# Last stage of a graph and expert layer merged into the experts' stage, group by group

### What does this kernel compute?

```python
x = x + gnn(layernorm(x), ...)            # x1, the graph layer
# experts, on xm = layernorm(x1); E = 16, K = 2, F = 512
gate_logits = xm @ gate_w + gate_b
topk_vals, topk_idx = jax.lax.top_k(gate_logits, K)
topk_w = jax.nn.softmax(topk_vals, axis=-1)
h = jax.nn.relu(jnp.einsum('bsh,ehf->bsef', xm, w1) + b1)
expert_out = jnp.einsum('bsef,efh->bseh', h, w2) + b2
sel = jnp.take_along_axis(expert_out, topk_idx[:, :, :, None], axis=2)
y = xm + jnp.sum(topk_w[..., None] * sel, axis=2)
mu = jnp.mean(y, axis=-1, keepdims=True)
var = jnp.var(y, axis=-1, keepdims=True)
out = x1 + (y - mu) / jnp.sqrt(var + EPS) * gamma + beta
```

### What does the change do?

The last stage's function goes, and its work becomes part of the experts' stage. All loops over pages are written out. Group `g` of row tiles can only have rows in pages up to `7 g + 21` (`final_page`), so its inputs are loaded 5 pages behind that page, its gathers begin on GpSimd 5 pages behind it, and VectorE does its finishing in six parts, one a page, from 4 pages behind it; ScalarE issues its output store 11 pages behind. The seventh group's final page is the last page, 63. The output bias is added by VectorE as it takes a page's output out of PSUM, in ScalarE's place; the bias rows come behind the weights in each weight row, which grows from 2052 to 2308 values. Normalising takes two fused operations for each tile, with `beta` added to `x1` ahead of it. In a page's turn VectorE first copies the transposed rows of the next page, then does a part of a group, and then takes out the former page's output. The old code of both stages is cut from the diff; so are the unchanged bodies.

```diff
 EX, FF = 16, 512
-WROW = (2 * D * FF + FF) // P
+WROW = (2 * D * FF + FF) // P + D
...
-    SLOTS, TURN = 4, 4
-    assert MT % TURN == 0 and TURN % SLOTS == 0 and TURN % 2 == 0
+    SLOTS = 4
+    LATE = MT - GRP * NG - 1
+    AFTER_LOAD, AFTER_POOL, AFTER_DVE, AFTER_OUT = 5, 5, 4, 11
+    assert GRP * P * 2 == GRP * EXT and LATE == (EX * (EXT - 1)) // EXT - 1
...
+        e = ph.sb("e", [P, 2, GRP, 2, D])
+        xm = ph.sb("xm", [P, 2, GRP, D])
+        x1 = ph.sb("x1", [P, 2, GRP, D])
+        y = ph.sb("y", [P, 2, GRP, D])
+        vec = ph.sb("vec", [P, 2, D])
+        st = ph.sb("st", [P, GRP, 6])
+        mv = ph.sb("mv", [P, GRP, 2])
+        rs = ph.sb("rs", [P, GRP])
...
+        U0, B0, D0, O0 = 0, KC * FF, KC * FF + FC, KC * FF + FC + FC * D
+        tiles = range(GRP)
+        PARTS = [range(0, 4), range(4, GRP)]
+        def final_page(g):
+            return GRP * g + GRP + LATE
+        def group(g):
+            return slice(g * GRP, (g + 1) * GRP)
+        def page(ap, j):
+            return rows(ap)[:, j * HALVES:(j + 1) * HALVES, :]
         @block.sync
         def _(sp):
+            def load(g):
+                if g > 1:
+                    sp.wait_ge(in_f, g - 1)
+                sp.dma_start(xm[:, g % 2, :, :], rows(A["xm_d"])[:, group(g), :]).then_inc(xm_l[g % 2], 16)
+                sp.dma_start(x1[:, g % 2, :, :], rows(A["x1_d"])[:, group(g), :]).then_inc(x1_l[g % 2], 16)
+            for j in range(MT + 5):
+                if j < MT:
+                    if j >= SLOTS:
+                        sp.wait_ge(x_f, j - SLOTS + 1)
+                    sp.dma_start(xt[:, j % SLOTS, :, :], page(A["disp_d"], j)).then_inc(xl[j % SLOTS], 16)
+                s = j - 5
+                if s >= 0:
+                    sp.wait_ge(yo_r, s + 1)
+                    sp.dma_start(page(A["eout_d"], s), yo[:, s % 2, :, :]).then_inc(yw[s % 2], 16)
+                for g in range(NG):
+                    if j == final_page(g) + AFTER_LOAD:
+                        load(g)
 
         @block.gpsimd
         def _(pool):
+            def weights(j):
+                s = j % SLOTS
+                if j >= SLOTS:
+                    pool.wait_ge(w_f, j - SLOTS + 1)
+                ch.step(pool.tensor_copy(ids[:, s:s + 1], K.wrow[:, j:j + 1]))
+                pool.indirect_dma_start(w[:, s, :], None, A["wexp"], bass.IndirectOffsetOnAxis(ids[:, s:s + 1], 0)).then_inc(wg_[s], 16)
+            def gather(g, part):
+                if part[0] == 0:
+                    if g > 1:
+                        pool.wait_ge(in_f, g - 1)
+                    for p in range(2):
+                        pool.wait_ge(yw[p], 16 * len(range(p, final_page(g) + 1, 2)))
+                for k, q in part_of(part):
+                    pool.indirect_dma_start(e[:, g % 2, k, q, :], None, A["eout_d"][0:(final_page(g) + 1) * EXT, :],
+                                            bass.IndirectOffsetOnAxis(K.pos[:, q, g * GRP + k:g * GRP + k + 1], 0)).then_inc(eg[g % 2][k], 16)
+            def part_of(part):
+                return [(i // 2, i % 2) for i in part]
+            def deviation(g, h):
+                k = slice(PARTS[h][0], PARTS[h][-1] + 1)
+                pool.wait_ge(st_r, 2 * g + h + 1)
+                inverse_deviation(pool, ch, K, rs[:, k], mv[:, k, 1])
+                pool.sem_inc(rs_r, 1)
+            for j in range(MT):
+                weights(j)
+                for g in range(NG):
+                    at = j - final_page(g) - AFTER_POOL
+                    if 0 <= at < 4:
+                        gather(g, range(4 * at, min(4 * at + 4, 2 * GRP)))
+                    if at == 6:
+                        deviation(g, 0)
+                        deviation(g, 1)
+            g = NG - 2
+            done = MT - final_page(g) - AFTER_POOL
+            gather(g, range(4 * done, 2 * GRP))
+            deviation(g, 0)
+            deviation(g, 1)
+            gather(NG - 1, range(0, 2 * GRP))
+            deviation(NG - 1, 0)
+            deviation(NG - 1, 1)
         @block.tensor
         def _(pe):
+            def down(j):
+                c.wait(hT_r)
+                c.wait(op_f)
...
+            turned(0)
+            for j in range(MT):
+                if j + 1 < MT:
+                    turned(j + 1)
+                up(j)
+                if j:
+                    down(j - 1)
+            down(MT - 1)
         @block.scalar
         def _(act):
+            def store(g):
+                act.wait_ge(y_r, 2 * g + 2)
+                act.dma_start(rows(A["out"][0:(NT - 1) * P, :])[:, group(g), :], y[:, g % 2, :, :]).then_inc(y_w[g % 2], 16)
+            for j in range(MT):
+                act.wait_ge(hp_r, j + 1)
+                for m in range(FC):
+                    ch.mark(act.activation(hT[:, j % 2, m, :], hp[:, j % 2, m, :], ACT.Relu, bias=w[:, j % SLOTS, B0 + m:B0 + m + 1]))
+                ch.wait()
+                act.sem_inc(hT_r, 1)
+                for g in range(NG):
+                    if j == final_page(g) + AFTER_OUT:
+                        store(g)
+            store(NG - 2)
+            g, t0 = NG - 1, (NG - 1) * GRP
+            act.wait_ge(y_r, 2 * g + 1)
+            act.dma_start(rows(A["out"][t0 * P:(t0 + 4) * P, :]), y[:, g % 2, 0:4, :]).then_inc(y_w[g % 2], 16)
+            act.wait_ge(y_r, 2 * g + 2)
+            act.dma_start(rows(A["out"][(t0 + 4) * P:(NT - 1) * P, :]), y[:, g % 2, 4:GRP - 1, :]).then_inc(y_w[g % 2], 16)
+            act.dma_start(A["out"][(NT - 1) * P:N, :], y[0:NLAST, g % 2, GRP - 1, :]).then_inc(y_w[g % 2], 16)
+            act.wait_ge(y_w[0], 16 * (len(range(0, NG, 2)) + 2))
+            act.wait_ge(y_w[1], 16 * len(range(1, NG, 2)))
         @block.vector
         def _(dve):
+            def entered(j):
+                dve.wait_ge(tr_r, j + 1)
+                ch.step(dve.tensor_copy(xT[:, j % 2, :, :], tr[:, j % 2, :, :]))
+                dve.sem_inc(xT_r, 1)
+                dve.sem_inc(x_f, 1)
+            def left(j):
+                dve.wait_ge(op_r, j + 1)
+                if j > 1:
+                    dve.wait_ge(yw[j % 2], 16 * (j // 2))
+                ch.step(dve.tensor_tensor(yo[:, j % 2, :, :], op[:, j % 2, :, :],
+                                          w[:, j % SLOTS, O0:O0 + D].unsqueeze(1).to_broadcast([P, HALVES, D]), ALU.add))
+                dve.sem_inc(op_f, 1)
+                dve.sem_inc(w_f, 1)
+                dve.sem_inc(yo_r, 1)
+            def mixed(g, part):
+                if part[0] == 0:
+                    dve.wait_ge(xm_l[g % 2], 16 * (g // 2 + 1))
+                    if g > 1:
+                        dve.wait_ge(y_w[g % 2], 16 * (g // 2))
+                for k in part:
+                    dve.wait_ge(eg[g % 2][k], 32 * (g // 2 + 1))
+                    ch.step(dve.scalar_tensor_tensor(out=y[:, g % 2, k, :], in0=e[:, g % 2, k, 0, :], scalar=K.wts[:, 0, g * GRP + k:g * GRP + k + 1],
+                                                     in1=xm[:, g % 2, k, :], op0=ALU.mult, op1=ALU.add))
+                    ch.step(dve.scalar_tensor_tensor(out=y[:, g % 2, k, :], in0=e[:, g % 2, k, 1, :], scalar=K.wts[:, 1, g * GRP + k:g * GRP + k + 1],
+                                                     in1=y[:, g % 2, k, :], op0=ALU.mult, op1=ALU.add))
+            def carried(g):
+                if g == 0:
+                    dve.wait_ge(cl, 32)
+                dve.wait_ge(x1_l[g % 2], 16 * (g // 2 + 1))
+                ch.step(dve.tensor_tensor(x1[:, g % 2, :, :], x1[:, g % 2, :, :], vec[:, 1, :].unsqueeze(1).to_broadcast([P, GRP, D]), ALU.add))
+            def statistics(g, h):
+                if g:
+                    dve.wait_ge(rs_r, 2 * g)
+                for k in PARTS[h]:
+                    ch.mark(dve.bn_stats(st[:, k, :], y[:, g % 2, k, :]))
...
+                dve.sem_inc(st_r, 1)
+            def centred(g, h):
+                for k in PARTS[h]:
+                    ch.mark(dve.scalar_tensor_tensor(out=y[:, g % 2, k, :], in0=y[:, g % 2, k, :], scalar=mv[:, k, 0:1], in1=vec[:, 0, :],
+                                                     op0=ALU.subtract, op1=ALU.mult))
+                ch.wait()
+            def scaled(g, h):
+                dve.wait_ge(rs_r, 2 * g + h + 1)
+                for k in PARTS[h]:
+                    ch.mark(dve.scalar_tensor_tensor(out=y[:, g % 2, k, :], in0=y[:, g % 2, k, :], scalar=rs[:, k:k + 1], in1=x1[:, g % 2, k, :],
+                                                     op0=ALU.mult, op1=ALU.add))
+                ch.wait()
+                dve.sem_inc(y_r, 1)
+                if h:
+                    dve.sem_inc(in_f, 1)
+            def finish(g, at):
+                if at == 0:
+                    mixed(g, range(0, 2))
+                if at == 1:
+                    carried(g)
+                    mixed(g, range(2, 4))
+                if at == 2:
+                    mixed(g, range(4, GRP))
+                if at == 3:
```

(216 more changed lines are left out.)

### What did one profiled run look like?

The page is one execution under the profiler, slowest core; times in us unless marked ns, Lnnn a source line. Parts: engine busy times, 40 slices in busy tenths (PEclk is TensorE's granted clock), DMA queues, the critical chain, the costliest instruction groups (busy, mean ns, idle before and its releaser), DMA issues. The chain is left out here.

```text
span 3288.6 us, 36232 instructions
## 1 busy us (share of the span) xinstructions
PE 2418.6 (74%) x10113; PEld 1588.7 (48%) x10113; DVE 2295.9 (70%) x3322; ACT 1454.4 (44%) x3387; POOL 1863.6 (57%) x1620
## 2 busy tenths in 40 slices
PE   7876056728888888888888882788894799999431
PEld 6732022314444444444444441556663688888210
DVE  8777358859999999999999993799974010011466
ACT  2386045536666666666666651344441122222100
POOL 5487622237877877877788773566755111111463
PEclk8888577869999999999999996889886899999655
DMA  5361433356777677677677675223323566665452
GB/s 183 110 249 14 175 106 116 136 175 182 202 204 202 197 203 203 195 204 197 192 205 209 195 182 126 63 91 118 118 69 106 191 203 217 200 211 198 151 165 92
DMA packets 420737, 538.83 MB, mean 164 GB/s; under 512 B 142575, under 2 KB 361338, under 8 KB 409850
## 3 DMA queue, kind: packets, MB, share of 16 engines
q0 software_dynamic: 67152, 221.92, 23.3%
q1 hardware_dynamic: 206858, 167.31, 16.8%
q10 hardware_dynamic: 146576, 147.87, 13.8%
HBM read 305.39 MB, written 231.58 MB: 163 GB/s over the span
## 5 line engine op out<-in xcount | busy, mean ns | idle before, releaser
L1233 POOL DMA_INDIRECT run_pay<-table,run_ids x798 | 962.5, 1206 | 243.0 <-issue 232.7
L1307 PE MATMUL run_ep<-run_pay,run_mask 128*128 128x260 f32 x1568 | 438.9, 397 | 46.9 <-ACTq L1414 46.9
L1564 DVE TENSOR_TENSOR_SCAN run_hh<-run_da,run_dbx 128x898 f32<-128x898 f32 x224 | 451.9, 2018 | 0.0
L1413 ACT ACTIVATE run_ob<-run_ep 128x260 f32<-128x260 f32 x784 | 300.9, 384 | 302.1 <-PE run_ep L1307 258.6
L1297 PE MATMUL run_ys<-run_hc,k_ident 128*128 128x448 f32 x896 | 406.6, 582 | 0.5 <-DVE run_hc L1521 0.5
L1307 PEld LDWEIGHTS run_ep<-run_pay,run_mask 128*128 128x128 f32 x1568 | 278.1, 190 | 206.1 <-issue 128.1
L2392 DVE COPY exp_xT<-exp_tr 128x512 f32<-128x512 f32 x64 | 44.2, 691 | 468.0 <-PE exp_tr L2324 464.3
L1389 ACT ACTIVATE run_da<-run_dt,run_a_neg 128x448 f32<-128x448 f32 x450 | 272.8, 654 | 0.1
L1521 DVE TENSOR_TENSOR run_hc<-run_hh,run_cc 128x896 f32<-128x896 f32 x224 | 242.4, 1082 | 16.6 <-PE run_cc L1270 4.3
L1513 DVE TENSOR_TENSOR run_pay<-run_pay,run_wp 128x1792 f32<-128x1792 f32 x112 | 225.4, 2013 | 34.5 <-ACT run_pay L1395 34.5
L2334 PE MATMUL exp_hp<-exp_xT,exp_w 128*128 128x256 f32 x1024 | 235.7, 384 | 11.8 <-DVEq L2393 6.8
(11 more groups left out here) (398 smaller groups left out, 4605.1 us busy)
## 6 DMA issues: line engine op xcount, KB each, us to landing
agg_d<-run_ob ACTq DMA_DIRECT2D x112, 910.0 KB, 5.1
disp_d<-prj_zero SPq DMA_DIRECT2D x16, 1024.0 KB
exp_xt<-disp_d SPq DMA_DIRECT2D x64, 256.0 KB, 7.0
eout_d<-exp_yo ACTq DMA_DIRECT2D x64, 256.0 KB, 2.2
dtu_d<-min_dtu SPq DMA_DIRECT2D x15, 896.0 KB, 3.6
run_pay<-table,run_ids POOLq DMA_INDIRECT x798, 3.8
szq_d<-min_szq SPq DMA_DIRECT2D x14, 896.0 KB, 4.6
run_szq<-szq_d SPq DMA_DIRECT2D x14, 896.0 KB, 6.3
```

The source lines that it names most:

```text
L1233: pool.indirect_dma_start(pay[:, g % RING, k, :], None, A["table"], bass.IndirectOffsetOnAxis(ids[:, g % GPC, k:k + 1], 0)).then_inc(gat[g ...
L1307: pe.matmul(ep[:, k % EB, 0:ROW], mask[:, g % 2, k, :], pay[:, g % RING, k, :], start=True, stop=True).then_inc(ep_r, 1)
L1413: ch.step(act.activation(ob[:, g % 2, k, :], ep[:, k % EB, 0:ROW], ACT.Copy))
L1564: ch.mark(dve.tensor_tensor_scan(hh[:, q, :, :].rearrange("p a t -> p (a t)"), da[:, q, :, :].rearrange("p a t -> p (a t)"), dbx[:, q, :, ...
```

### What were the times without the change?

| | before |
|---|---|
| median time (us) | 3289.25 |
| the profiled execution: time, span (us) | 3290.35, 3288.6 |
| TensorE, VectorE, ScalarE, GpSimd busy over the span (us) | 2418.6, 2295.9, 1454.4, 1863.6 |
| DMA, mean over the span (GB/s) | 164 |
| first and last matmul on expert weights (start, us) | 2573.4, 3057.8 |
| output store of the last group issued (us) | 3281.99 |

### What was expected?

TensorE was taken to bound the experts' stage. From 3289 us, 188 us of the part behind the last expert matmul go and 15 us of page stretch come back: 3116 us, range 3097 to 3150 us.

### Faster or slower?

The kernel now needs 5.8% less time.

The kernel takes 3097.51 us after the change, the median of four executions (3094.97 to 3104.34), against 3287.93 us before (four executions, 3286.18 to 3297.82). The ratio is 0.9418, with a 95% interval from 0.9403 to 0.9433: it became faster by 190 us. The profiled execution took 3094.97 us, its span is 3093.3 us.

The account below looks back on a forecast made before the run.

Parts of the forecast that it names:

- the main mechanism: Experts' stage: six of seven groups finish within pages that leave VectorE nine tenths free, bias matmuls go; 188 us saved.
- the DMA stretch: Experts' pages: some weights come late and page stores queue on SyncE behind group loads, adding an estimated 15 us.
- The tail: Behind the last expert matmul: 230 us before, 42 us left for group seven after the change.
- Output copy and store: Behind the last expert matmul: taking out and storing the last page's output, 4 us.
- Gathers: Behind the last page, for group seven: 14 gathers of 1.14 us with a gap each, about 18 us.
- Landing and mixing: Behind the last page, for group seven: the last gather's landing and its mixing, 5 us.
- statistics, centring and scaling: Behind the last page: these operations on what is left of group seven, 8 us.
- the end: Close of the kernel after the last store's issue: 6.6 us before, put at 7 us.
- TensorE's own pace: Experts' stage: TensorE bounds it at the full clock, 36 matmuls to a page, about 7.5 us for each of 64 pages.
- the DMA term: Last 38 pages: share at most 0.70 with bias rows, plus 0.29 from finishing, about 0.99, so some weights come late.
- VectorE rarely holds TensorE: Experts' pages: VectorE takes on at most 141 us of finishing plus output copies, but copies transposed rows a page ahead.
- The slower side: Last 38 pages: late-weight waits drop the clock from 1.00 to 0.50, doubling 285 us; near 3385 us, slower 0.04.

### Why was the prediction right and where it was wrong?

The prediction was 3116 us with a range from 3097 to 3150 us. The direction and the main mechanism held. The gain was forecast at 173 us and is 190 us: the median, 3097.51 us, lies 0.5 us above the lower end of the range, and two of its four executions lie below that end. The account of the pages, with the DMA stretch in it, failed.

**Main cause, as forecast.** Six of the seven groups of the last stage are finished while TensorE works on the expert pages. With the same operations put behind the last page instead, the kernel took 3246.0 us; among the pages it takes 3097.5 us. The overlap is thus 148.5 us of the gain. Another 30.8 us come from the finishing's new form, which has fused operations and no bias matmuls and does not wait for a meeting of all engines: with the old finishing and the page loop written out the kernel took 3276.7 us, and 3246.0 us with the new one, both behind the pages. The border between these two is soft: in the kernel with the finishing behind the pages VectorE waited 34.7 us for the inverse deviations (one over the standard deviation of each row), which GpSimd computed behind the next group's gathers, so by an estimate that takes all of that wait away the overlap would be worth 114 us and the new form 66 us. Another 9.6 us come from the written-out loop alone (3286.4 to 3276.7 us). Perfetto Trace Analysis, a page of the Trainium skill, says in its section on optimization strategy that interleaving stretches that are limited by different engines may improve performance; the trace agrees, with TensorE at 239 of 240 us beside VectorE at 129.

**The tail: right in its sum, in part by luck.** What is left behind the last matmul was forecast at 42 us and takes 43.5 us, so that 186.9 us went where 188 were forecast. The terms are off and cancel. Output copy and store took 10.4 us, not 4: VectorE was finishing group six until 4.1 us after the last matmul, which the sum had not foreseen, and the copy and the store's landing took another 6. Gathers took 18.6 us (forecast about 18; 14 times 1.14 us with the gap of 0.26 us that the rows before show would have been 19.5). Landing and mixing took 2.9 us, not 5; statistics, centring and scaling with their stores' issue 7.1 us, not 8; the end 4.5 us, not 7. The 6.6 us behind that 7 were counted from the start of the last store but one; from the start of the last one it was 6.2 us before and 5.1 us after.

**The stretch of the pages: the step that failed.** The sum gave the pages 15 us more, for weights that come late at a DMA share near 0.99; they take 9.3 us less. Two terms were wrong.

The first was not in the sum. I took the 7.5 us that a page took before for TensorE's own pace. It was an average: four pages to a loop turn, and at each turn's end TensorE did not transpose the next page ahead, which cost 0.70 us (30.20 us for a turn, 29.50 us for four pages of 7.38 us). Fifteen such ends are 10.5 us. Writing the loop out in the old kernel, with nothing else changed, gave 9.6 us and a page of 7.38 us.

The second was the DMA term. I added shares, 0.70 for the pages with longer weight rows and 0.29 for the finishing, and from 0.99 concluded that weights come late and that TensorE waits for them. Measured are 0.67 for pages with longer rows alone and 0.86 with the finishing, over 240 us, so the finishing added 0.19. A part of that is less traffic, 78 GB/s in place of the 91 GB/s that the forecast amounts to (six sevenths of 140 GB/s over 217 us, spread over 285 us). And TensorE never waited for weights. They do land later, after a median of 8.1 us in place of 6.4 and at most 10.0 us, but four slots issue them earlier than that: 13.7 us ahead of their use in the early pages and, since the finishing also delays their issue, 8.0 to 13.7 us ahead in the late ones. The tightest of them landed 1.8 us before its use. With three slots in place of four the kernel took 3165.5 us and TensorE waited 43.0 us for weights. Its early pages took 8.09 us and its late ones 8.50; the 0.41 us between them, over 37 pages, happen to make the 15 us that I had put into the sum, but they are rough and hold for three slots, so they do not confirm that term. With four slots it is nothing.

**VectorE rarely holds TensorE: right, and due to the order.** VectorE held TensorE once, for 1.0 us, although it waited 57 us for gathers. With the copy of the next page's rows put last in each page's turn the kernel took 3210.6 us, and TensorE waited for VectorE 62 times, 98.8 us in all. That is 113 us more: over half of the gain hangs on that copy's place.

**The slower side: did not happen.** The rival was that waits for late weights let the granted clock fall to 0.50. It stays at 1.00 from 2770 to 3010 us, in the pages with finishing, with TensorE busy for 239 of these 240 us. With three slots, where TensorE waited 43 us in all and at most 2.9 us at a time, the mean clock of the same stretch was still 0.98: it fell to 0.50 three times, for 3.4 us each. Waits of that size did not halve it for the stretch.

### What carries over to other kernels?

Before adding a transfer's load to a stage, find the time by which each transfer is issued ahead of its use, and compare its landing time with that; here a sum of busy shares near one said less. Take that lead where the merged work runs, since it can shrink it: here from 13.7 to 8.0 us. Look at the pitch between turns as well as the mean: a loop's end that drains a pipeline shows as a short wait that recurs once a turn, and writing the loop out, as merged work needs anyway, gives it back. When side work goes onto an engine that feeds the bound one, put what the bound engine needs next ahead of the side work and ahead of what it has just produced.

### What did the runs show of the hardware?

Busy shares of the DMA engines did not add up here. Weight rows of 2308 values in place of 2052 raised the traffic from 214 to 232 GB/s and left the share at 0.67, while the page stores moved to another queue. With the short rows the share was 0.63 at 210 GB/s before the loop was written out and 0.67 at 214 GB/s with it written out, so the share does not follow the bytes alone. The finishing traffic added 78 GB/s (232 to 310) for 0.19 of share, which is 410 GB/s for a whole share, whereas behind the pages it moved 168 GB/s at a share of 0.53, or 317 GB/s for a whole share. Why the engines were busy for less time with each byte where the two kinds of work overlapped was not tried.
